# Reordering the opening, the weight casts and the query evictions of a two-layer graph and attention kernel

**Trace summary.** One profiled execution on the slowest core, in us unless ns is written; L12 is line 12 of the kernel. 1 busy time (PEld: TensorE's weight loads), 2 busy tenths in 40 slices (PEclk: granted clock), 3 DMA queues, 4 the chain that ended last, 5 costly groups with the idle time before them and its releaser, 6 DMA issues. The chain is left out here.

```text
span 343.3 us, 6498 instructions
## 1 busy us (share of the span) xinstructions
PE 322.8 (94%) x2245; PEld 275.7 (80%) x2245; DVE 234.0 (68%) x429; ACT 194.5 (57%) x461; POOL 198.0 (58%) x172
## 2 busy tenths in 40 slices
PE   7999989899999999997989889999999998999996
PEld 7879867699666899975879668878799767899884
DVE  4999997649686604485799684255528788899700
ACT  3898869447992530454177992387436873475300
POOL 4898740146990660305256997299176981779900
PEclk9999999999999999999999999999999999999999
DMA  7970470049994170000039997035133551000000
GB/s 247 344 276 1 138 240 2 0 124 317 390 310 118 50 184 14 0 2 31 0 124 285 387 373 251 30 131 188 49 115 102 196 191 45 32 2 1 2 31 31
DMA packets 25842, 45.93 MB, mean 134 GB/s; under 512 B 3794, under 2 KB 3794, under 8 KB 25810
## 3 DMA queue, kind: packets, MB, share of 16 engines
q1 hardware_dynamic: 25522, 45.47, 39.8%
q10 hardware_dynamic: 288, 0.05, 0.1%
HBM read 44.99 MB, written 0.52 MB: 133 GB/s over the span
## 5 line engine op out<-in xcount | busy, mean ns | idle before, releaser
L2015 POOL TENSOR_TENSOR wl<-wraw,wh 128x512 fp32r<-128x512 f32 x123 | 167.5, 1361 | 53.9 <-ACT wh L1727 41.9
L1727 ACT CAST wh<-wraw 128x512 fp32r<-128x512 f32 (+1 forms) x136 | 78.1, 623 | 15.4 <-PE bank L568 4.7
L577 PE MATMUL bank<-XT,wh 128*128 128x256 f32 x208 | 51.4, 285 | 1.7 <-DVE Q L1369 0.7
L577 PE MATMUL bank<-XT,wl 128*128 128x256 f32 x208 | 50.9, 283 | 0.0
L577 PEld LDWEIGHTS bank<-XT,wh 128*128 128x128 f32 x208 | 39.8, 191 | 3.2 <-issue 1.4
L577 PEld LDWEIGHTS bank<-XT,wl 128*128 128x128 f32 x208 | 39.8, 191 | 0.0
L2005 POOL TENSOR_TENSOR rstd<-ve,half 128x1 f32<-128x1 f32 x14 | 8.5, 606 | 46.2 <-DVE ve L1158 43.7
L1786 ACT ACTIVATE PR<-bank,nmax 128x256 f32<-128x256 f32 (+1 forms) x64 | 29.2, 468 | 4.9 <-DVE nmax L1336 2.7
L584 PE MATMUL bank<-XT,wh 128*128 128x256 f32 x208 | 28.7, 283 | 0.0
L1345 DVE COPY PT<-bank 128x512 f32<-128x512 f32 (+1 forms) x32 | 19.7, 647 | 10.5 <-PE bank L862 10.5
L584 PEld LDWEIGHTS bank<-XT,wh 128*128 128x128 f32 x208 | 26.6, 192 | 0.0
(11 more groups left out here) (303 smaller groups left out, 715.8 us busy)
## 6 DMA issues: line engine op xcount, KB each, us to landing
wraw<-in_weights SPq DMA_DIRECT2D x88, 256.0 KB, 4.8
wraw<-in_sp_w SPq DMA_DIRECT2D x28, 256.0 KB, 5.1
wraw<-in_ffn_w SPq DMA_DIRECT2D x24, 256.0 KB, 6.2
wraw<-in_tm_w SPq DMA_DIRECT2D x16, 256.0 KB, 7.4
rslot<-in_rows SPq DMA_DIRECT2D x9, 256.0 KB, 5.0
X<-in_x SPq DMA_DIRECT2D x2, 256.0 KB, 3.2
router_w<-in_routers SPq DMA_DIRECT2D x1, 512.0 KB
out<-ZN SPq DMA_DIRECT2D x2, 256.0 KB, 2.0
```

The lines of the kernel that those rows point to most:

```text
L577: mm(ps[:, f * N:(f + 1) * N], part[:, token(2 * (j % 2) + f)], src[0][:, c, :], start=begin, stop=False, skip_group_check=True)
L1727: s.copy(parts(k)[0], raw(k, choice)).then_inc(high_done, 1)
L2015: g.tensor_tensor(lo, raw(k, choice), hi.bitcast(F32), ALU.subtract).then_inc(low_done[0], 1)
```

**Starting point.**

| what | value |
|---|---|
| median of 3 runs | 346.5 us (346.25 to 347.53) |
| the profiled execution | 345.06 us, span 343.3 us |
| TensorE matmul (PE) busy | 322.8 us (94%) |
| VectorE (DVE) / ScalarE (ACT) / GpSimd (POOL) busy | 234.0 / 194.5 / 198.0 us |

**Task.**

```python
edge_index = jnp.stack([src, dst])                     # 4096 edges
xn = _layernorm(x)
x = x + _L0_gnn_ref(xn, edge_index, ...) + _L0_mix_ref(xn[None], ...)[0]
x = x + _L0_ffn_ref(_layernorm(x)[None], ...)[0]       # routed attention "ffn"
xn = _layernorm(x)
x = x + _L1_gnn_ref(xn, edge_weight, edge_index_t, ...) + _L1_mix_ref(xn[None], ...)[0]
# _L1_ffn_ref:
xn = _ln(x, norm_s_w, norm_s_b)
spatial_out = _spatial_experts(xn, idx_s, ...)         # attention "sp", output weight sp_o
xt = _ln(x, norm_t_w, norm_t_b)
temporal_out = _temporal_experts(xt, idx_t, ...)       # attention "tm", causal
fused = _cross_mha(spatial_out, temporal_out, ...)     # attention "cr"
x = x + fused
x = x + gelu(_ln(x, ...) @ mlp_w1.T + mlp_b1) @ mlp_w2.T + mlp_b2
```

**Patch.** All changes are of order; no operation is added or removed except five warming matmuls. In the opening VectorE takes the norm's statistics before the gate's maximum and before the first target one-hots, which move behind the low parts of `mix_v`; GpSimd makes one source one-hot instead of two before the reciprocal roots, and the other behind `mix_k`. In the attentions ScalarE casts weight quarters behind other heads: none behind head 0, three behind the last. In "sp" VectorE reads out the temporal queries before it copies the last pair's transposed probabilities. In "tm" ScalarE reads out the spatial output before the last three casts.

```diff
@@ -139,7 +139,7 @@
 
 TURN = turns()
 ATTENTIONS = ["ffn", "sp", "tm", "cr"]
-QUARTERS_BEHIND = [[0], [1], [2], [3], [4], [5], [], [6, 7]]
+QUARTERS_BEHIND = [[], [0], [], [1], [2], [3], [4], [5, 6, 7]]
 LOWS_BY_VECTOR, LOWS_BY_POOL = ["ffn", "cr"], ["sp", "tm"]
 SPLIT_SCORES = ["ffn", "sp", "cr"]
 
@@ -920,7 +920,7 @@
             pe.wait_ge(gate_max, 1)
             transpose(take("gateT")[:, 0:P], gmax[:, 0:1].broadcast_to([P, P]), ident[:, :])\
                 .then_inc(full_of("gateT"), 1)
-            keep_warm(14)
+            keep_warm(9)
             turn_tile("xT0", XN, LN_IN0, 0)
             keep_warm(2)
             turn_tile("xT0", XN, LN_IN0, 1)
@@ -1312,7 +1312,7 @@
                                                       ALU.add, ALU.subtract)
                     last.then_inc(read_of(job), 1)
 
-            def attention(name, behind_scores, behind_probs=lambda: None):
+            def attention(name, behind_scores, ahead_of_last=lambda: None, behind_probs=lambda: None):
                 a, causal = ATTENTIONS.index(name), name == "tm"
 
                 def invert_sums(j):
@@ -1339,6 +1339,8 @@
                         behind_scores()
                     if p == HP - 1:
                         invert_sums(0)
+                    if p == HP:
+                        ahead_of_last()
                     for h in pair_of(p - 1):
                         w = 3 * P if causal else 4 * P
                         filled(dve, f"{name}.t{h}")
@@ -1405,18 +1407,15 @@
             v.tensor_reduce(gmax[:, 0:1], ew[:, 0, :], AX.X, ALU.max).then_inc(gate_max, 1)
             v.tensor_copy(edge_f[:, :, :], edge_i[:, :, :]).then_inc(dst_ready, 1)
             dve.wait_ge(dst_ready, 1)
-            filled(dve, "iota")
-            target_hots(0)
+            for t in range(NT):
+                dve.wait_ge(x_loaded[t], 16)
+                ln_stats(LN_IN0, t, X)
             filled(dve, "gateT")
             v.tensor_reduce(gmax[:, 1:2], bank("gateT")[:, 0:P], AX.X, ALU.max).then_inc(read_of("gateT"), 1)
             stored(dve, "gateT")
             v.tensor_scalar(gmax[:, 2:3], gmax[:, 1:2], 0.0, -1.0, ALU.max, ALU.mult).then_inc(gate_neg, 1)
             for t in range(NT):
-                dve.wait_ge(x_loaded[t], 16)
-                ln_stats(LN_IN0, t, X)
-            for t in range(NT):
                 ln_apply(LN_IN0, t, X, XN)
-
             dve.wait_ge(gate_exp, 1)
             link(v.tensor_scalar(ewr[:, 0, :], ew[:, 1, :], SMALLEST, None, ALU.max))
             v.tensor_tensor(ewr[:, 1, :], ew[:, 1, :], ewr[:, 0, :].bitcast(F32), ALU.subtract).then_inc(weight_parts, 1)
@@ -1424,6 +1423,8 @@
             for t in range(NT):
                 turned_low("xT0", XT, t)
             weight_low("mix_v")
+            filled(dve, "iota")
+            target_hots(0)
             target_hots(1)
             weight_low("mix_k")
             source_hots(1)
@@ -1659,7 +1660,7 @@
 
             attention("sp", lambda: value_row(1, "sp_v"), temporal_queries)
             value_row(0, "tm_v")
-            attention("tm", lambda: value_row(1, "tm_v"), spatial_low)
+            attention("tm", lambda: value_row(1, "tm_v"), behind_probs=spatial_low)
             for j in range(2):
                 scaled_query(f"cr_q.{j}", j, lambda c: column("cr_bq", c))
             for j in range(2):
@@ -1786,10 +1787,10 @@
                         last = s.activation(PR[:, h % 4, t * N:t * N + keys], bank(f"{name}.s{h}")[:, t * N:t * N + keys],
                                             ACT.Exp, bias=nmax[:, h, t:t + 1], accum_out=psum_[:, h, t:t + 1])
                     last.then_inc(read_of(f"{name}.s{h}"), 1)
+                    if name == "tm" and h == H - 1:
+                        spatial_high()
                     for n in QUARTERS_BEHIND[h]:
                         round_quarter(quarters[n])
-                if name == "tm":
-                    spatial_high()
                 if a:
                     lows_there(act, ATTENTIONS[a - 1], 1)
                 for j in range(2):
@@ -2038,12 +2039,12 @@
             assert made[0] == IOTA_CONST
 
             pool.wait_ge(dst_ready, 1)
-            source_hots(0, range(2))
+            source_hots(0, range(1))
             rsqrt(LN_IN0)
             pool.wait_ge(ln_out, 2 * LN_IN0 + 2)
             weight_low("mix_v")
             weight_low("mix_k")
-            source_hots(0, range(2, EG))
+            source_hots(0, range(1, EG))
             weight_low("mix_q")
             weight_low("gnn")
             make(g.iota(desc[:, :], [[-1, 4]], base=4, channel_multiplier=0, allow_small_or_imprecise_dtypes=True))
```

**Predicted.** TensorE, 94% busy, was taken as the bound, so only its waits could pay: opening 0, probabilities' waits -1.5, queries' wait -0.7, in sum -2.2 us, giving 344.3 us from 346.5, range 342.8 to 346.3.

**Outcome.** Change in run time: -1.1%.

The changed kernel took 343.43 us (342.12 to 343.49) against 346.99 us of the kernel before beside it: ratio 0.989, 95% interval 0.9857 to 0.9923. In a later set of runs on one chip, with more of both, it took 343.69 us against 346.45 us: ratio 0.9925, interval 0.9907 to 0.9944. The second is the better measure of the size: 2.6 us faster (1.9 to 3.2), and the first interval overlaps it.

The account below looks back on a forecast made before the run.

Parts of the forecast that it names:

- The opening counts for nothing: Opening: TensorE's earlier start is given back waiting for VectorE's key-value sums, which cost 0.8 us already; gain about 0.
- The estimate that the second target one-hots would start between 13.6 and 14.1 us: VectorE's opening: the moved 1.22 us now stand before the second target one-hots, which started at 13.80 us before.
- The moved 1.2 us of one-hots: Opening: with the first target one-hots off the norm's front, the second normalised tile should come about 1.2 us sooner.
- 1.5 of the 2.5 us of waits for probabilities go: Attentions: exponentials from head 1 on run one or two casts earlier, saving 1.5 us of TensorE's 2.5 us waits.
- The queries' wait of 0.7 us goes whole: End of "sp": both query evictions fit VectorE's 4.71 us idle before the last pair's first copy, saving 0.7 us.
- The spatial output's new place gains nothing: ScalarE in "tm": moving the spatial output's read-out gains nothing, since no wait of TensorE names it.
- The other side: Moved one-hots delay key-value sums by 1 us or more, attention waits only change releaser: 347 us; no separate chance given.

**Why the prediction was right, and where it was off.**

The forecast was 344.3 us, 2.2 us faster. The kernel became 3.6 us faster by the medians of the first four runs (343.43 us) and 2.6 us in a larger set of runs (1.9 to 3.2). The main cause is that ScalarE makes the probabilities of an attention before it casts coming weights, and VectorE reads out the temporal queries before TensorE needs their bank: the casts' new order alone made the kernel 1.6 us faster (0.9 to 2.2), the queries' alone 1.4 us (0.8 to 2.0), and with the opening put back the rest of the change kept 2.8 us (2.2 to 3.4).

- **The opening counts for nothing.** Right, also in its reason, that TensorE's earlier start is given back where it waits for VectorE's key-value sums. With the opening's order alone the kernel took 345.94 us against 346.18 (0.8 us faster to 0.4 us slower). The norm is ready 1.6 us sooner, but TensorE's wait for those sums grew from 0.8 to 1.7 us, and to 1.9 us in a second trace of the changed kernel; it had come to that wait 0.4 and 1.4 us sooner. The estimate that the second target one-hots would start between 13.6 and 14.1 us was missed in the first trace (about 14.5 us: 13.41 + 2.34 less the 1.21 us of one) and met in the second (about 13.6 us). The moved 1.2 us of one-hots had not been the only thing between the norm and VectorE's next work: in the first trace VectorE idled 1.44 us for ScalarE's high part of the transposed tile, and TensorE's warming matmuls lasted until its transposes began at 8.36 us, so the earlier tile was used only 0.2 us sooner.
- **1.5 of the 2.5 us of waits for probabilities go.** The size held (1.6 us), but by two errors that cancel, which is luck. The waits fell by more: TensorE waited 2.5, 3.6 and 2.8 us for probabilities in the three traces with the old casts, and 0.2 to 0.6 us in the four with the new ones. What the prediction did not see is that a sooner attention meets GpSimd elsewhere: TensorE's wait for the spread sums was 0.5 to 1.5 us in those three traces and 1.7 to 2.6 us in those four. The two waits together fell from 3.9 us in the mean to 2.5.

  The cause of the longer wait is VectorE's copy that spreads the inverted sums for TensorE. It takes 0.43 us when no subtraction of GpSimd runs as it begins, and up to 1.5 us among GpSimd's subtractions of low parts, which did not come sooner. The subtraction that is running sets its length: in seven traces each of the 40 copies that began during a subtraction ended 0.28 us behind that subtraction's end, and the 16 others took 0.43 us. The kernel before had such long copies too (0.43 to 1.52 us, median 0.63), but TensorE waited only 0.8 us for them in all; in the changed kernel the median is 0.96 and 1.02 us. In "sp" these copies took back all that the casts gave alone (31.86 against 31.89 us).

  With the copy written as reductions, which always took 0.74 to 0.75 us, the changed kernel gained another 1.0 us by the medians (342.69 us), with intervals that overlap by a little. The Trainium skill, "SBUF — State Buffer", section "Who interferes with whom", says that a VectorE copy can take a port pair that GpSimd shares, where one blocks the other for a whole instruction, and that a reduction on trn2 never contends. This case's traces agree: the copy took 0.43 us alone and up to 1.53 us where it had to outlast a running subtraction, and each of sixteen reductions took 407 to 420 ns.
- **The queries' wait of 0.7 us goes whole.** The mechanism was right, and this term was sized too small. With the queries read out early and nothing else, the wait left the list, and the copies of the last pair were not later, since both evictions fitted into VectorE's idle time. The kernel gained 1.4 us (0.8 to 2.0). The stage of "sp" shrank by 0.85 us in that kernel's trace; where the rest lies, if it is real, was not settled.
- **The spatial output's new place gains nothing.** TensorE's wait in front of the cross queries (0.6 us) is there before and after, and no wait names ScalarE's read-out. It was not run alone; the casts' 1.6 us and the queries' 1.4 us leave nothing for it in the 2.8 us that all three gave together.
- **The other side,** 347 us because VectorE's full stretch delays the key-value sums, did not come: where the sums came later in the trace after (TensorE's first matmul on them at 44.65 instead of 44.22 us), a later wait for GpSimd's low parts, 0.6 us before and 0.3 after, took most of it up.

The first traces showed 1.7 us between the spans where the medians of the larger set showed 2.8. About 1 us of such a difference is the choice of the execution: with the old casts the "ffn" stage took 17.2, 18.4 and 18.2 us in three traces, and the one of before was the quick one; with the new casts it took 17.1 us in four of four.

**What to carry to other kernels.**

When an engine off the critical path has both urgent and deferrable work (here exponentials and weight casts), put the deferrable work behind the last urgent item before an idle stretch, and check the waits of the bottleneck engine for it by name; a sooner start at the front pays nothing while another engine is full up to the next meeting point. After each such gain look for the next releaser in the list: here it was a copy of 0.43 us that lasted up to 1.5 us when it moved into another engine's work. Compare stages over several traces of kernels that share the stage before reading half a microsecond out of one pair.

**What the runs showed of the hardware.**

The same VectorE copy of 128x512 float32 from a broadcast 128x8 source lasted 427 to 1,529 ns within one execution, by how much of a GpSimd subtraction (1.26 to 1.29 us each at these places) was left when it began: it ended 279 to 286 ns behind that subtraction's end in each of 40 cases, and took 426 to 429 ns in the 16 where none was running. The wait can set the pace of TensorE and makes executions of one program differ: two traces of the changed kernel differ by 0.27 us in "sp", and TensorE's wait for this copy there was 0.73 and 1.00 us. The reductions that replaced it cost more where no subtraction runs (0.74 against 0.43 us a pair) and still won 1.0 us in the whole, by the medians.
